# Adding the output projection's bias to the residual on GpSimd instead of as a K=1 matmul

**Trace summary.** How to read it: one execution, slowest core, us unless ns; L and a number is a source line. 1 busy time by engine, 2 the same in 40 slices (tenths; PEclk the granted TensorE clock), 3 DMA queues, 4 the chain that set the end, 5 groups by cost and what they waited for, 6 DMA issues and landing times.

```text
span 2743.9 us, 35369 instructions; the slowest of 8 cores (2736.1 to 2743.9 us)
## 1 busy us (share of the span) xinstructions
PE 2655.6 (97%) x12848; PEld 1203.0 (44%) x12880; DVE 965.1 (35%) x1235; ACT 692.6 (25%) x1139; POOL 174.7 (6%) x303
## 2 busy tenths in 40 slices
PE   5999999999999999997889899999999999999998
PEld 2444444444444444443344344444444444444443
DVE  6666666441211111335777431111133121111142
ACT  3444445202311111104455341111110331111110
POOL 0022222200000000001000000000000000000000
PEclk9999999999999999999999999999999999999999
DMA  6665545554044444564432523222235202222243
GB/s 188 161 191 168 175 154 165 145 151 144 16 100 100 100 98 99 142 196 104 100 74 67 155 64 99 76 76 77 77 96 186 92 23 77 77 77 77 77 127 107
DMA packets 174776, 307.50 MB, mean 112 GB/s; under 512 B 73232, under 2 KB 73232, under 8 KB 173840
## 3 DMA queue, kind: packets, MB, share of 16 engines
q1 hardware_dynamic: 141504, 175.71, 24.2%
q0 software_dynamic: 32672, 127.95, 15.1%
q10 hardware_dynamic: 432, 1.57, 0.2%
HBM read 229.68 MB, written 77.59 MB: 112 GB/s over the span
## 4 chain that ended last, share of the span: by engine, by line
PE 88%; DVE 4%; DMA 4%; issue 3%; ACT 1%; DVEq 0%; POOL 0%; SPq 0%; ACTq 0%; POOLq 0%
PE ps L775 56%; PE ps L734 15%; PE ps L823 14%; PE ps L852 3%; DMA qtr<-qn 1%; DMA u<-k 1%; DMA wl<-k2c_scr 1%; DVE qsm L1443 0%; DVE qmx L1430 0%; DVE abn L1398 0%; DVE abn L1399 0%; DMA xst<-x_scr 0%; DMA pg<-x_scr 0%; DVE xb L1484 0%; DMA k2c_scr<-k2ob 0%
## 5 line engine op out<-in xcount | busy, mean ns | idle before, releaser
L775 PE MATMUL ps<-act,wl 128*128 128x512 f16 x7168 | 1548.5, 379 | 1.7 <-DVE act L1209 1.2
L775 PEld LDWEIGHTS ps<-act,wl 128*128 128x128 fp8e4 x7168 | 701.0, 98 | 848.5 <-issue 3.9
L734 PE MATMUL ps<-xnf,d0w 128*128 128x512 f16 x2048 | 447.3, 382 | 10.0 <-DVE d0w L1184 7.7
L734 PEld LDWEIGHTS ps<-xnf,d0w 128*128 128x128 fp8e4 x2048 | 201.2, 98 | 255.2 <-issue 16.8
L972 ACT ACTIVATE act<-ps,deriv 128x512 f16<-128x512 f32 x256 | 174.1, 687 | 406.0 <-PE ps L734 406.0
L823 PE MATMUL ps<-wl,hid 128*128 128x512 fp8e4 x1024 | 223.0, 379 | 3.2 <-DMA wl<-k2c_scr 3.2
L1008 ACT ACTIVATE hid<-tmp,deriv 128x512 f16<-128x512 f32 x64 | 45.9, 718 | 559.9 <-DVE tmp L1300 559.9
L1289 DVE TENSOR_TENSOR tmp<-ps,tmp 128x512 f32<-128x512 f32 x64 | 44.3, 691 | 377.8 <-PE ps L775 374.8
L823 PE MATMUL ps<-wl,act 128*128 128x512 fp8e4 x768 | 167.1, 379 | 0.0
L1295 DVE TENSOR_TENSOR tmp<-ps,tmp 128x512 f32<-128x512 f32 x64 | 44.2, 691 | 321.4 <-PE ps L775 321.4
L823 PEld LDWEIGHTS ps<-wl,hid 128*128 128x128 f16 x1024 | 99.9, 98 | 124.9 <-issue 5.0
(11 more groups left out here) (125 smaller groups left out, 1476.9 us busy)
## 6 DMA issues: line engine op xcount, KB each, us to landing
wl<-k1c_scr SPq DMA_DIRECT2D x336, 256.0 KB, 2.6
k1c_scr<-wl POOLq DMA_DIRECT2D x112, 256.0 KB, 2.8
wl<-k2c_scr SPq DMA_DIRECT2D x112, 256.0 KB, 5.2
stg<-k SPq DMA_DIRECT2D x64, 256.0 KB, 6.1
d0w<-d_scr SPq DMA_DIRECT2D x24, 512.0 KB, 3.9
xh<-x_in POOLq DMA_DIRECT2D x18, 512.0 KB, 9.5
u<-k SPq DMA_DIRECT2D x16, 512.0 KB, 6.4
x_scr<-xh POOLq DMA_DIRECT2D x16, 512.0 KB, 4.1
```

The lines of the kernel that those rows point to most:

```text
L734: i = e.matmul(bank[b], d0w[:, nb % 3, c, q * 128:(q + 1) * 128], xnf[:, c, th * 512:(th + 1) * 512], start=(c == 0), stop=(c == 7))
L775: m = e.matmul(bank[b], wl1[:, slot(hp, r), c, :], act[:, L1_B[p], c, :], start=(i < 3 and c == 0), stop=(c == 15), skip_group_check=True)
```

**Old kernel.**

| what | value |
|---|---|
| time, median of 3 runs | 2746.01 us (2745.47 to 2747.81) |
| the profiled execution's own time | 2745.41 us |
| its span, slowest core | 2743.9 us (cores 2736.1 to 2743.9) |
| granted clock of TensorE, mean by core | 0.991 to 0.992 |
| busy share of the span: TensorE / VectorE / ScalarE / GpSimd | 97% / 35% / 25% / 6% |
| the chain of waits from 1452 to 1552 us, share of the K=1 matmuls (L846) | 4.4% |
| VectorE idle at the start of attention, until tile 2's page `xst` has landed | 11.55 us, to 1256.16 |

**Reference program.**

```python
# x: (8, 2048, 1024) float32
x = x + 0.5 * ffn(layernorm(x))
x = x + attn(layernorm(x))
x = x + 0.5 * ffn(layernorm(x))

def attn(x):                        # 16 heads of 64, buckets of 64 tokens
    q, k, v = x @ Wq.T, x @ Wk.T, x @ Wv.T
    q = softmax(q * 64**-0.25);  k = elu(k * 64**-0.25) + 1
    # context: cumulative sum over buckets of k^T v, divided by the cumulative
    # sum of k, shifted by one bucket; attn = q @ context
    return attn @ Wo.T + bo

def ffn(x):                         # weights are +1 or -1
    h = relu(s0 * (concat([x, -x]) @ w0)) * 2
    h = relu(s1 * (h @ w1)) * 2
    return s2 * (h @ w2)
```

**Change tried.** The K=1 matmuls and the row of ones go. `bo` is loaded as float32 into all 128 partitions, ahead of the pages of `xb` in GpSimd's queue, into memory of the feed-forward's temporary. In iteration i GpSimd adds it to the whole residual page of tile i, once that page has landed (tiles 0 to 7) or has been read by the layer norm's subtract-and-scale (tiles 8 to 15). VectorE's addition of the bank waits for that add.

```diff
-    bo_b = nxt("bo_b", [1, D], BF16, 2048)
+    bo_b = at_("bo_b", TMP, [128, D], F32)
-    onesrow = nxt("onesrow", [1, 128], BF16, 256)
...
+            def add_bo(t):
+
+                if t == 0:
+                    e.wait_ge(bo_in, 16)
+                if t < 8:
+                    e.wait_ge(xb_in[t % 4], 16 * (t // 4 + 1))
+                else:
+                    e.wait_ge(aap_s[0], t + 1)
+                e.tensor_tensor(out=res_page(t), in0=res_page(t), in1=bo_b[:], op=ALU.add
+                                ).then_inc(bo_add, 1)
...
-                e.dma_start(out=bo_b[:], in_=bo_d).then_inc(bo_in, 16)
+                e.wait_ge(l2d, n_l2d(1, "c123"))
+                e.dma_start(out=bo_b[:], in_=bo_d.broadcast_to([128, D])).then_inc(bo_in, 16)
                 for t in range(4):
                     load_xb(t)
                 load_xa(2)
                 for i in range(NT + 2):
                     if i + 3 < 8:
                         load_xa(i + 3)
+                    if i < NT:
+                        add_bo(i)
                     if i >= 2:
                         store_x2(i - 2)
                     if 4 <= i + 1 < 8:
                         load_xb(i + 1)
...
                 if kind == "o":
-                    if t == 0:
-                        e.wait_ge(bo_in, 16)
                     e.wait_ge(at_ev, 2 * t + 2)
-                    e.matmul(out, onesrow[0:1, :], bo_b[0:1, h * 512:(h + 1) * 512],
-                             start=True, stop=False)
...
-                                 start=(c == 0 and kind != "o"), stop=(c == 7))
+                                 start=(c == 0), stop=(c == 7))
...
             def o_out(t, h):
                 cols = res_page(t)[:, h * 512:(h + 1) * 512]
                 wait_unit(e, "o", t, h)
-                if t < 8:
-                    e.wait_ge(xb_in[t % 4], 16 * (t // 4 + 1))
-                else:
-                    e.wait_ge(aap_s[0], t + 1)
+                e.wait_ge(bo_add, t + 1)
                 e.tensor_tensor(out=cols, in0=unit_bank("o", t, h), in1=cols, op=ALU.add
                                 ).then_inc(o_add, 1)
```

More of the change, by code:

```diff
@@ L250, in build_program @@
     w_cast = S("w_cast")
-    wk_in, wv_in, wq_in, wo_in, bo_in = S("wk_in"), S("wv_in"), S("wq_in"), S("wo_in"), S("bo_in")
+    wk_in, wv_in, wq_in, wo_in, bo_in, bo_add = S("wk_in"), S("wv_in"), S("wq_in"), S("wo_in"), S("bo_in"), S("bo_add")
     xa_in = [S(f"xa_in{i}") for i in range(2)]
@@ L1126, in _ @@
                 load_page(e, c)
-            e.wait_ge(setup_dve, 12)
+            e.wait_ge(setup_dve, 11)
             for c in range(9):
@@ L1514, in attention @@
                         a_stats(1, i - 2)
-            e.memset(onesrow[:], 1.0).then_inc(setup_dve, 1)
             e.memset(epsc[:], EPS_LN).then_inc(setup_dve, 1)
@@ L1528, in _ @@
                             op0=ALU.is_lt).then_inc(setup_dve, 1)
-            e.wait_ge(setup_dve, 7)
+            e.wait_ge(setup_dve, 6)
             e.tensor_tensor(out=deriv[:, 0:2], in0=deriv[:, 0:2], in1=deriv[:, 2:4],
                             op=ALU.subtract).then_inc(setup_dve, 1)
-            e.wait_ge(setup_dve, 8)
+            e.wait_ge(setup_dve, 7)
             e.tensor_tensor(out=deriv[:, 2:4], in0=deriv[:, 0:2], in1=scol[:, 0:2],
                             op=ALU.mult).then_inc(setup_dve, 1)
-            e.wait_ge(setup_dve, 9)
+            e.wait_ge(setup_dve, 8)
             e.scalar_tensor_tensor(out=deriv[:, 2:3], in0=deriv[:, 2:3], scalar=8.0 / H1_SCALE,
@@ L1540, in _ @@
                             scalar2=None, op0=ALU.mult).then_inc(setup_dve, 1)
-            e.wait_ge(setup_dve, 11)
+            e.wait_ge(setup_dve, 10)
             e.tensor_tensor(out=deriv[:, 2:3], in0=deriv[:, 2:3], in1=scol[:, 2:3],
```

**Estimate beforehand.** Bounds in turn: VectorE's wait for an x page, VectorE's queue with q's transposes (18.6 us per tile), then TensorE (16.1). Hold-ups +9, load +2, gain -2.5: about +9 us, giving 2755 us, range 2746 to 2763.

**Effect.** The edit hardly moved the run time (+0.35%).

The kernel after the change takes 2754.58 us (median of 17 runs) against 2746.22 us for the kernel before (17 runs), measured together: 8.4 us more. The ratio is 1.0035, with a 95% interval of 1.0024 to 1.0047: 0.35% slower, some 9.6 us, and 6.6 to 12.9 us by the interval. A few executions of every kernel fell into a slower state of a whole die, and all times and ratios of this document from here on leave them out (with them the two medians, of 20 runs each, are 2754.93 and 2746.89 us).

What follows compares the result with a forecast made beforehand.

Steps and rivals of the forecast that it cites:

- The adds hold VectorE up: Attention loop from tile 8 on: GpSimd's add delays subtract-and-scale, perhaps two-SBUF-input operations; about six tiles at 1.5 us, 9 us.
- Tiles 5 to 7 add into slack: Tiles 5 to 7 of attention: the adds run after their page lands, into slack; no loss counted.
- Of the 5 us that the removed matmuls could give, half is kept: TensorE's stretch 4.4 us, first tiles some 0.6; hold-ups leave about half in TensorE's stretch, 2.5 us back in all.
- The load of 512 KB costs 2 us: Ahead of the awaited x page, while VectorE idles 11.55 us: the bias loaded as 128 rows adds about 2 us.
- The rival, that the add holds nothing up: GpSimd's add does not delay VectorE: matmuls give 5 us, load takes 2, kernel 2743 us; chance of faster 0.05.

**Why the prediction was right.**

The main cause of the 0.35% is that GpSimd's adds make VectorE stand still in a stretch where VectorE's queue is the bound. With the adds alone left out the kernel took 2743.5 us, against 2754.6 with them and 2746.2 before. With the same adds moved into VectorE's wait for the transpose of q it took 2746.3 us. With each add replaced by a memset of the same length, which reads nothing, it took 2748.4 us: the multiplication `qn` of the q softmax was then not held (0.69 us), while the layer norm's subtract-and-scale still was (2.33 us). So it is where the adds fall and that they read, not that GpSimd is taken up, that costs.

The forecast was a sum of three terms: +9 us of hold-ups, +2 us for the load and -2.5 us for the removed matmuls.

- **The adds hold VectorE up, 9 us over about six tiles of 1.5 us.** Right in cause and size. On all eight cores each held `qn`, `kk` (VectorE's step on k) and subtract-and-scale ended 0.55 to 0.57 us after the add that held it. In tiles 8 to 10 it was the layer norm's subtract-and-scale, 2.40 us instead of 0.81, as forecast: the loop there grew from 18.6 to 20.2 us. In tiles 1 to 3 it was `qn`, which has two inputs in SBUF and was called only possible. From the first matmul of `wk` to the end of the pipeline's iteration with tile 10's add (its second `qt`, VectorE's last step on q) it is 210.0 us with the adds and 199.4 without them (means of eight cores, one execution each). Of these 10.6 us, 1.1 are tile 2's page, which happened to land later in that execution; 9.5 are left to the adds.
- **Tiles 5 to 7 add into slack.** Right in the time: those tiles took 18.6 to 19.2 us, as before. On some cores a `kk` was held there to 2.84 us (0.69 alone), but the wait for the transpose followed and took it up.
- **Of the 5 us that the removed matmuls could give, half is kept, 2.5 us.** Right in size. From the end of that iteration to the issue of the last page it is 108.1 us before, 102.8 without the adds and 105.9 with them: 5.2 us could be had, 2.2 were kept. The reason was named only in general: the held `qn` (2.2 us instead of 0.69) made VectorE the bound of most of that stretch too, at 16.4 us per tile against 16.1 before and 15.2 without the adds. The gain per tile was larger than two matmuls of 0.32 us, since the matmul behind each was 0.10 us longer than the rest; it is 0.84 us.
- **The load of 512 KB costs 2 us.** Right where it was expected. VectorE got tile 2's page 21.0 us after the first matmul of `wk`, 18.3 before; in the three other kernels run with the load (adds left out, moved, or replaced by memsets) this was 19.8 to 20.0 us, and without the load 18.0. The times of whole kernels (2743.5 us with the load and 2739.3 without, both without the adds) would allow more, and their intervals overlap.
- **The rival, that the add holds nothing up**, gave 2743 us. The kernel without the adds took 2743.5 us, so its price was right and its condition was not met.

From before to after the profiled executions show +9.1 us of hold-ups, +2.7 us until tile 2's page and -2.2 us behind tile 10, together the 9.6 us by which attention grew. Some luck is in so close a match: the six tiles were taken, not worked out, three of them were held in an operation that was only perhaps to be held, and the time of the landing alone varies by more than a microsecond from one execution to the next.

The Trainium skill, "SBUF — State Buffer", section "Who interferes with whom", states that a VectorE instruction with two SBUF inputs contends with a GpSimd instruction that reads SBUF, and not with one that only writes it. The traces agree: `qn` took 3.10 us beside the add and 0.69 us beside the memset.

**What to carry to other kernels.**

Before work is put on an idle GpSimd, find what VectorE does in the same microseconds: an operation with two SBUF inputs, or a subtract-and-scale of the kind here (one input, 1024 elements in 0.81 us, where the two-input ones take 0.69 us for 512), waits for the end of GpSimd's add where the two meet. Where VectorE has an idle gap of the same length, one wait that puts the add there brings the loss back; here it was worth some 8 us (2754.6 us against 2746.3). And a removed instruction is worth its time only in the stretch that its engine bounds, and only until the next engine's loop.

**What the runs showed of the hardware.**

- GpSimd's add of 1024 fp32 elements in each of 128 partitions took 2.33 to 2.37 us where VectorE did not hold it up. The Trainium skill, "GPSIMD Engine Reference", section "3.1 Elementwise — side-by-side cycle accounting", has 4497 ns for 2048 elements; half of that, 2.25 us, is an estimate from it, and the measured one is a little longer.
- Either engine can be the one that waits. In tiles 4 to 7 of the kernel after, 25 adds on the eight cores began while VectorE was in a `kk`. There the `kk` took its usual 0.68 us, and the add took 2.38 to 2.90 us and ended 2.20 to 2.21 us after it. One of them (core 2; the row of `kk` holds two):

```profile
1377.14 1.29 DVE L1428 SCALAR_TENSOR_TENSOR kk<-kex,kre 128x512 bf16<-128x512 f32 x2
1377.80 2.84 POOL L600 TENSOR_TENSOR xb<-xb,bo_b 128x1024 f32<-128x1024 f32 x1 [5.07 <-DMA xb<-x_scr]
```

- The recorded starts do not always tell who waits. `qn` is recorded as started 0.10 to 0.30 us ahead of the add in thirty-two cases on eight cores; all the same it took 3.02 to 3.22 us and ended 0.55 to 0.57 us after it. The Trainium skill, "SBUF — State Buffer", section "Who interferes with whom", says that the order of issue, not the shape of the operations, decides who blocks; the adds that began within a `kk` agree, and these starts of `qn` do not show it. Spans on GpSimd are rough, and why `qn` was the one to wait is not shown.
- Two memsets in a row can hold one operation through both. In the kernel before, a subtract-and-scale that started at 1238.21 us, within the first memset, lasted 5.20 us, to the end of the second; in the kernel after the same operation got between them (1.75 us), and the second memset was the longer for it, 4.06 us instead of 3.52.
